# Two decoder layers on one core: layer 1's attention re-timed into rounds on opposite array strips, layer 0's context units in pairs

**Profiler page.** How to read it: one execution, slowest core, us unless ns; L and a number is a source line. 1 busy time by engine, 2 the same in 40 slices (tenths; PEclk the granted TensorE clock), 3 DMA queues, 4 the chain that set the end, 5 groups by cost and what they waited for, 6 DMA issues and landing times.

```text
span 883.1 us, 13749 instructions
## 1 busy us (share of the span) xinstructions
PE 714.6 (81%) x5218; PEld 475.4 (54%) x5219; DVE 426.4 (48%) x1130; ACT 265.8 (30%) x457; POOL 141.2 (16%) x163
## 2 busy tenths in 40 slices
PE   4788988888988863899698888898889888863885
PEld 2353554554555442899446455555464556432775
DVE  1556466756736425233245553555446644533453
ACT  1323323422430220222135135213522352130331
POOL 3221021211211102133200100100110011021333
PEclk9988999999998786999789997988699879885998
DMA  9600000000002004677310000100010001002762
GB/s 351 258 26 0 2 1 25 25 2 25 6 21 97 35 38 142 193 229 235 107 66 32 1 1 2 49 0 2 25 49 1 2 25 50 1 25 66 206 182 71
DMA packets 37798, 59.07 MB, mean 67 GB/s; under 512 B 9520, under 2 KB 26032, under 8 KB 36848
## 3 DMA queue, kind: packets, MB, share of 16 engines
q1 hardware_dynamic: 34384, 46.76, 17.1%
q0 software_dynamic: 3072, 7.38, 2.3%
q10 hardware_dynamic: 288, 4.19, 1.3%
HBM read 50.68 MB, written 13.71 MB: 73 GB/s over the span
## 4 chain that ended last, share of the span: by engine, by line
PE 67%; DVE 11%; ACT 9%; issue 5%; DMA 5%; POOL 2%; SPq 1%; POOLq 0%; ACTq 0%; DVEq 0%
PE ps L1538 7%; PE ps L826 7%; PE ps L278 6%; PE ps L839 6%; PE ps L874 4%; PE ps L1548 4%; PE ps L1242 3%; DVE neg_max L1075 3%; PE ps L1259 2%; ACT pT L1004 2%; PE ps L884 2%; PE ps L1222 2%; PE ps L1268 2%; PE ps L1202 2%; PE ps L896 2%
## 5 line engine op out<-in xcount | busy, mean ns | idle before, releaser
L1075 DVE TENSOR_REDUCE neg_max<-ps 128x4 f32<-128x1024 f32 x64 | 78.2, 1225 | 77.9 <-PE ps L826 77.8
L278 PE MATMUL ps<-cst 128*128 128x512 f32 (+1 forms) x126 | 74.5, 725 | 36.4 <-DMA sorted<-rows_all,pos 24.6
L1398 DVE SCALAR_TENSOR_TENSOR am<-ps,cst 128x768 f32<-128x768 f32 x64 | 60.2, 953 | 45.8 <-PE ps L1242 45.8
L1538 PE MATMUL ps<-pT,w 128*128 128x128 f32 x576 | 72.6, 280 | 10.7 <-issue 5.6
L1340 ACT ACTIVATE w<-am 128x768 f32<-128x768 f32 x64 | 53.9, 842 | 81.1 <-DVE am L1398 72.4
L1538 PEld LDWEIGHTS ps<-pT,w 128*128 128x128 f32 x576 | 67.9, 194 | 14.0 <-issue 10.0
L1440 POOL DMA_INDIRECT sorted<-rows_all,pos x32 | 32.7, 1021 | 189.4 <-DVE pos L393 182.1
L1242 PE MATMUL ps<-qa,ka 32*128 32x128 f32 (+1 forms) x512 | 61.3, 375 | 0.3 <-DVE am L1398 0.3
L278 PEld LDWEIGHTS ps<-cst 128*128 128x128 f32 x126 | 26.6, 233 | 64.3 <-issue 56.1
L1242 PEld LDWEIGHTS ps<-qa,ka 32*128 32x128 f32 x512 | 48.4, 208 | 15.7 <-issue 9.1
L839 PE MATMUL ps<-qs,gla_own 32*128 32x256 f32 x256 | 44.6, 493 | 10.0 <-ACT pT L1004 8.3
(11 more groups left out here) (249 smaller groups left out, 1268.1 us busy)
## 6 DMA issues: line engine op xcount, KB each, us to landing
w<-in_w SPq DMA_DIRECT2D x24, 512.0 KB, 3.6
sorted<-in_no_rows SPq DMA_DIRECT2D x2, 3096.0 KB, 23.2
w<-in_w SPq DMA_DIRECT2D x24, 256.0 KB, 3.0
w<-in_w ACTq DMA_DIRECT2D x2, 2048.0 KB, 8.7
pT<-sorted SPq DMA_DIRECT2D x12, 256.0 KB
kept<-sorted SPq DMA_DIRECT2D x12, 256.0 KB
ctxT<-in_ctxT SPq DMA_DIRECT2D x4, 512.0 KB, 4.2
gla_own<-in_keys SPq DMA_DIRECT2D x4, 512.0 KB, 4.4
```

The lines of the kernel that those rows point to most:

```text
L278: pe.matmul(bank(b)[:, 0:cols], ident, cst[:, 0:cols], start=True, stop=True)
L1075: v.tensor_reduce(neg_max[:, 2 * b:2 * b + 2, h0:h0 + 2].rearrange("p t j -> p j t"), ps[:, p:p + 2, :].rearrange("p j (t k) -> p j t k", ...
L1398: v.scalar_tensor_tensor(out[:, :, 0:3 * P], ps[:, 4 * (u % 2):4 * (u % 2) + 2, 0:3 * P], -CLIP, C("clip_mask").unsqueeze(1).broadcast_to( ...
L1538: k = pe.matmul(bank(lane(s) + 1 + half)[:, at * P:(at + 1) * P], w1[:, s * cols + c * P:s * cols + (c + 1) * P], xsT[:, s, :], start=True ...
```

**Starting point.**

| | us |
|---|---|
| median of 3 executions | 880.92 |
| range of the 3 | 880.88 to 897.6 |
| the profiled execution | 885.41 |
| its span, first to last instruction | 883.1 |
| mean granted clock of TensorE | 0.894 |

**Task.**

```python
x += L0_attn(ln(x))          # gated linear attention, 8 heads, chunks of 64
x += L0_xattn(ctx, ln(x))    # 8 heads of 16 on a context of the same length
x += L0_ffn(ln(x))           # 8 experts, top 1, silu(a)*g
x += L1_attn(ln(x))          # 16 heads of 8, latents of 32, rope (4 of 12), clip to +-80, causal softmax
x += L1_xattn(ctx, ln(x))    # 8 heads of 16, keys and values are the context itself
x += L1_ffn(ln(x))           # 8 experts, top 1, relu, biases
```

**Modification.** Layer 0:

- `PLACES` is new: context units go out two at a time, an even and an odd one with nothing planned between them (before: 9.5, 11.2, 12.9, 14.6, ...). The two bank pairs stay. Pieces of `pe_gla` and its partners move by some tenths.
- `to_tokens` is four transposes a batch in place of four selection matmuls; DVE picks the columns out of the strips.

Layer 1:

- Time is counted in steps, one own-attention unit n (0 to 63) a step. `pe_context` works by batch (8 in all) and lags by 13 steps; from there on each step holds one context unit, placed right ahead of the own-attention scores and always on the other two strips. Context and router of a quad no longer wait for a whole quad.
- From step 12 on, own-attention scores have one bank pair (0,1), context units another (2,3), all other matmuls share banks 4 and 5 in turn, each waiting until the use two before it has been read.
- The rope part of the queries is joined with the latents: two matmuls (`m_qa`, `m_qb`) and three DVE operations, then one matmul a group instead of two.
- Own attention goes to tokens by transposes, in two halves a batch.
- LayerNorm for the context runs by batch (2 tiles), for the router by quad, with statistics of its own (`"r"`).
- Warm matmuls are left only ahead of the first LayerNorm and the last, and one ahead of each context unit after step 64 (`keep_busy`).
- Keys and values of the context are loaded by batch, three and two buffers deep; POOL fills `mask_row` with ones once.

Experts: 23 slots in place of 24 in each layer (2048/128 + 8 - 1), the last turn has three.

```diff
+USED = B * T // P + EXP - 1
...
-        PLACES = ({("K", 0): 0, ("V", 0): 3.5, ("Q", 0): 7.4, ("M", 0): 9.5, ("M", 1): 11.2, ("M", 2): 12.9,
...
+        PLACES = {("K", 0): 0, ("V", 0): 5, ("Q", 0): 7.4, ("M", 0): 9.5, ("M", 1): 9.6, ("M", 2): 12.9,
+                  ("M", 3): 13, ("N", 0): 14.1, ("M", 4): 16.3, ("M", 5): 16.4, ("M", 6): 19.6, ("M", 7): 19.7,
+                  ("E", 0): 22.4, ("E", 1): 22.5, ("N", 1): 23, ("E", 2): 25.5, ("E", 3): 25.6, ("E", 4): 29,
...
-                        i = pe.matmul(bank(use_bank(layer, "T", b, q))[:, t * X_COLS:(t + 1) * X_COLS],
-                                      on[b][:, g * T + t * P:g * T + (t + 1) * P],
-                                      C("x_sel")[:, g * X_COLS:(g + 1) * X_COLS], start=(g == 0), stop=(g == XG - 1))
+                        i = pe.transpose(bank(use_bank("T", b))[:, (t * XG + g) * P:(t * XG + g + 1) * P],
+                                         on[b][:, g * T + t * P:g * T + (t + 1) * P], ident)
...
+        def xm_at(h, i):
+            return MU * h + X_LAG + i // 2 * 4 + i % 2
+        def xe_at(h, i):
+            return MU * h + X_LAG + 10 + i // 2 * 4 + i % 2
+        IN_AT = {"ln": 4.70, "lat": 5.70, "qa": 6.20, "qb": 6.70, "k": (7.30, 7.70, 8.30, 14.10), "v": 10.80,
+                 "q": (13.60, 14.85, 15.20, 16.60)}
...
+        OUT_AT = {"tok": (9.45, 9.70), "turn": 10.05, "out": 10.55, "strips": 11.40, "N": X_LAG + 7.85, "T": X_LAG + 18.60}
+        R_AT = {"L": X_LAG + 28.90, "R": X_LAG + 29.40, "rank": X_LAG + 31.40}
...
+        def m_pair(n):
+            return 2 if n < X_LAG - 1 and n % 2 else 0
...
+            for n in range(MX * q, MX * (q + 1)):
+                yield n + 0.05
+                scores(n)
+                if n % MX >= 2 and n % 2 == 0:
+                    yield n + 0.60
+                    values(n - 2)
...
+        def keep_busy(pe, at):
+            if at >= MX * QUADS + 1:
+                pe.wait_ge(S("mo"), MG * QUADS)
+                warm(pe, 7, 1, T)
...
+                    pe.matmul(bank(shared(*use)), W("m_q")[:, g * P:(g + 1) * P], tq, start=True, stop=True)\
...
-            for k in range(SLOTS):
+            for k in range(USED):
```

**After the run.** Run time went down by 11.6%.

The changed kernel takes **783.7 us** (median of four runs; 886.3 for the kernel before beside it): a ratio of 0.884, with a 95% interval of 0.872 to 0.897. Run again beside other kernels it took 781.4, ratio 0.883 (0.878 to 0.887). The forecast was 787. Executions of one kernel differ by up to 4% with the clock that they are granted, and ratios leave the disturbed ones out. The profiled execution took 779.2 us, its span is 777.4: 105.7 less than before.

The account below looks back on a forecast made before the run. PE's issued work and the waits between its pieces were taken as the bound. From 885.4 us, 74 (layer 1), 15 (layer 0) and 5 (experts) leave 791; the median being 4.5 lower than the profiled execution gives 787, range 744 to 837.

Parts of the forecast that it names:

- The 64 steps: Layer 1's own-attention stage: 3.47 full quads at 66 us make 229 us, 3.6 us a step.
- price list: Layer 1, PE's work for a full quad summed from prices per piece: 68 us before, 53 after.
- factor of 1.25: Layer 1 quad: (90.3 - 5.2)/68, waits growing with the work, so 53 us of PE work take 66.
- The tail: Layer 1, last clip to last logits: one batch's chain of pieces and some 25 hand-overs, 45 us.
- Layer 0: Paired context units and tokens by transposes: 5 us a period for three periods, 15 us; the fourth 0.
- 6 x 0.8: Layer 0, each quad: six more pairs of units running together save 0.8 us each, 4.8 us of PE's work.
- Experts and first clip: One expert slot fewer in each layer, 5 us together; layer 1's first clip 4 us earlier, at 451.
- No overlap: Rival, layer 1 steps: units and scores follow each other, losing 38 to 48 us, 825 to 835 in all; chance 0.14.
- VectorE as the bound: Rival, layer 1 steps: DVE becomes the bound, the 64 steps take 184 us, 742 in all; chance 0.10.
- Low clock: Rival, layer 1 steps: mean clock falls from 0.83 to 0.65, steps take 292 us, 850 in all; chance 0.10.
- Lock step: Rival, layer 1 steps: PE and DVE never overlap, steps take 349 us, 907 in all; slower from 5.3 a step; chance 0.03.

Follow-up runs that it names:

- e6: Changed kernel with own-attention scores also waiting for ScalarE's exponential of the step before, no work added; 838.1 us (0.934).
- e1: Changed kernel with layer 1's own-attention pairs of heads in swapped order, so unit and scores lie on the same row strips; four executions took 792 to 826 us.
- e4: Changed kernel with each projection of own keys and queries issued twice on PE; 811.1 us (0.916).
- e5: Changed kernel with one more VectorE operation, which nobody waits for, behind each of the 64 clips; 800.9 us.
- e7: Changed kernel with layer 1's tail reordered: no fillers, last units in pairs on opposite strips, new places for what they wait for; 778.7 us (0.877).
- e10: e9 with the strips' transposes 0.68 step later in the steps and the output matmuls behind the values next to them; 786.7 us (0.892).
- e9: e7 with eight fillers of 512 columns put back in the tail, only where PE stood waiting; 775.2 us (0.878).

**Why the prediction came out.**

The total is right, 787 against 783.7, but so close by luck: two errors, of 30 and 21 us, largely cancel, and one mechanism was not there.

**The 64 steps: right work, wrong factor.** The price list gave PE 53 x 3.47 = 184 us; it is busy 181.9. (So near partly by luck: the list prices some 55 rounds at 1.13 us, and there were 47, six of them at 1.8, with 17 own scores by themselves.) The step that failed is the factor of 1.25 taken over from the kernel before ("I let the rest of the waits grow with the work"): it is 199.4/181.9 = 1.10. In the quad of the earlier trace rows the factor holds two things: 79.3 busy us stand against 68 by the price list, 11.3 more, and beside the units' 5.2 there were 5.8 us of waits. The waits came as forecast, 17.5 us in 3.47 quads, 5.0 each. The longer busy time did not come. It looks like clock: that quad's 0.83 gives away up to 15 of its 90.3 us, the 0.99 of the steps next to nothing. In e6 added waits, and no added work, bring such a cost back, 28 us by the estimate above. Such a cost need not scale with the work. That it went here with the waits of the earlier trace rows is argued from e6 and not shown; whether the missing warms and the new transposes had a part in it, no run tells. Steps took 3.1 us, not 3.6, and the term was 30 us too small a gain. Of the 75 us, e1 shows some 15 for work side by side; the shares of the clock, the dropped projections and the dropped warms were not measured one by one.

**The tail: 45 forecast, 65.9.** The sum took each hand-over at 0.15 to 0.3 us and every unit at full clock. In fact the last batch's pieces stand behind other work in PE's list (E units behind values that wait for an exponential, the maxima behind the rank), and from the last units on the clock is 0.59. The kernels with other orders, fillers moved or left out with them, put 8 to 10 us of the 21 on the order; the same code took 60.2 us in e4 at a clock of 0.95, and 71.6 in e5 at 0.77, which makes the clock about as large. The two overlap, since e7 ran at 0.70. What the chain of hand-overs itself costs was not taken apart.

**Layer 0: size right, cause wrong.** 12.9 against 15, 12.2 of it in the three periods (3.5, 1.9 and 6.8) and almost none in the fourth, as forecast. But the step "6 x 0.8" less PE work did not come: 186.2 busy us became 185.5. What went are PE's waits for queries, exponentials and masked scores, 27.7 idle us that became 16.2. In the kernel before they were, in the three periods:

```profile
PE ps L826 <- DVE qs L1059: 4.4, 3, 1.7
PE ps L874 <- ACT pT L1002: 4.1, 5, 1.5
...
PE ps L435 <- DVE am L651: 2.2, 2, 1.1
```

A pair can run together only where nothing is listed between its units, and for the E units that did not hold.

**Experts and first clip** were each forecast some 2.5 us too small (5.8 and 6.5 us), the last turn of layer 1 one too large; why was not looked into.

**Rivals.** No overlap: refuted by 41 rounds of 47; e1 shows its price, 38 to 48 by the forecast and 15 in truth, since there are 47 rounds and not 51, a longer round partly fills waits that are there anyway, and the factor of 1.25 was in it too. The Trainium skill ("TensorE: Matmul & The Clock Gate", Part 3) has matmuls start in strict program order. Here scores start at 540.58 while matmuls of the unit listed ahead of them start as late as 541.30, so on separate strips the trace does not agree. VectorE as the bound: refuted by e4, and e5 by its steps speaks against it. Low clock: 0.99, with 44 transposes a quad and no warms. By the Trainium skill (same page, Part 4) transposes don't count as activity in the same way; no sign of that is in these steps. Lock step: 3.1 us a step against 5.3.

**What to carry to other kernels.**

Split a stage's excess over its price list into waiting and longer work before scaling it. Longer work for the same instructions can be clock or lost overlap: the granted clock bounds the first (e1 had 21.8 us of it at 1.00, all overlap; e6 had 39.7, of which at most 30 can be clock). Time on separate row strips was saved here only where the two pieces stood next to each other and were both free to start; read that from one timeline before counting pairs. A wait that is moved can be paid by whoever stands behind it in the in-order list of the engine that now serves it: in e10 some 8 us of waits went and 10 came.

**What the runs showed of the hardware.**

Two units in a row on opposite strips took 1.16 us for all sixteen matmul instructions at 647.7 us of e9 and 1.69 at 630.7 of e7, both at a clock of 1.00; what decides was not found. In the tail of the changed kernel the granted clock was 1.00 from 656 to 667 us, with PE busy 10.1 of the 11, and 0.59 from 668 to 695, with a wait of 1.31 us between the two (667.9). But behind a longer wait in the same tail, 1.49 us at 643.05, it had stayed at 1.00 up to then. In e7 it was 0.51 behind a wait of 2.17 us. What tells these waits apart was not found.
